# A graph layer's prologue on one core: order of the table stores, place of the bt2 add, zeroing of the ring

**Trace summary.** The page is one execution under the profiler, slowest core; times in us unless marked ns, Lnnn a source line. Parts: engine busy times, 40 slices in busy tenths (PEclk is TensorE's granted clock), DMA queues, the critical chain, the costliest instruction groups (busy, mean ns, idle before and its releaser), DMA issues.

```text
span 1671.2 us, 45769 instructions
## 1 busy us (share of the span) xinstructions
PE 1266.1 (76%) x12304; PEld 1095.7 (66%) x12305; DVE 1296.6 (78%) x6314; ACT 791.3 (47%) x2648; POOL 1201.6 (72%) x1260
## 2 busy tenths in 40 slices
PE   7747888766777666665789788788888788788884
PEld 6635555544455555555688787787778787787783
DVE  7889998888888887876567777687777677777776
ACT  5633233322223232223466666566666556566663
POOL 4277777777777777777777777777777777777770
PEclk9979889899888888887899999999999989899996
DMA  7675555555555555555666666676666666667662
GB/s 187 205 209 154 153 153 156 152 149 149 151 150 151 151 150 151 151 150 152 186 206 202 184 196 197 182 205 191 186 204 190 201 183 196 194 187 204 184 201 51
DMA packets 218610, 290.63 MB, mean 174 GB/s; under 512 B 45658, under 2 KB 165806, under 8 KB 218258
## 3 DMA queue, kind: packets, MB, share of 16 engines
q0 software_dynamic: 59328, 162.08, 34.2%
q1 hardware_dynamic: 158132, 126.30, 26.8%
q10 hardware_dynamic: 992, 0.33, 0.1%
HBM read 272.29 MB, written 15.64 MB: 172 GB/s over the span
## 4 chain that ended last, share of the span: by engine, by line
POOL 46%; issue 20%; DVE 11%; DMA 10%; PE 8%; SPq 1%; ACT 1%; DVEq 1%; POOLq 1%; ACTq 0%
POOL region L908 46%; DMA parts<-slot_rows 5%; DMA region<-node_table,idx_stage 3%; PE psum L568 3%; PE psum L543 2%; DMA idx_stage<-src_idx 1%; DVE relu_dot L553 1%; DVE psum L548 1%; DVE onehotT L527 1%; DVE parts L585 1%; PE psum L598 0%; SPq L731 0%; DVEq L1587 0%; DVE parts L584 0%; PE psum L630 0%
## 5 line engine op out<-in xcount | busy, mean ns | idle before, releaser
L908 POOL DMA_INDIRECT region<-node_table,idx_stage x1236 | 1182.2, 956 | 408.9 <-issue 401.2
L568 PE MATMUL psum<-weighted,region 128*128 128x128 f32 x2488 | 387.7, 305 | 0.6 <-DVE aggrT L572 0.6
L543 PE MATMUL psum<-b_window,onehotT 128*128 128x128 bf16 x3708 | 288.6, 234 | 114.7 <-DVE onehotT L527 114.3
L558 ACT ACTIVATE weight<-score,be_bc 128x4 f32<-128x4 f32 x310 | 92.0, 297 | 579.7 <-DVE relu_dot L553 578.9
L562 ACT ACTIVATE weighted<-psum,weight 128x128 f32<-128x128 bf16 x1240 | 353.5, 368 | 16.2 <-PE psum L531 3.6
L568 PEld LDWEIGHTS psum<-weighted,region 128*128 128x128 f32 x2488 | 343.1, 214 | 0.7 <-ACT weighted L562 0.7
L543 PEld LDWEIGHTS psum<-b_window,onehotT 128*128 128x128 bf16 x3708 | 243.1, 105 | 131.6 <-issue 107.8
L553 DVE SCALAR_TENSOR_TENSOR relu_dot<-psum,we_bc 128x128 bf16<-128x128 f32 x1240 | 286.4, 287 | 12.4 <-DVE psum L548 1.3
L548 DVE TENSOR_TENSOR psum<-psum,region 128x512 f32<-128x512 f32 x310 | 213.6, 689 | 73.4 <-SPq L756 73.0
L590 PE MATMUL psum<-parts 128*128 128x500 bf16 (+2 forms) x340 | 111.3, 388 | 122.7 <-DVE parts L585 112.2
L598 PE MATMUL psum<-parts 128*128 128x256 bf16 x1176 | 199.7, 280 | 1.9 <-ACT weighted L562 1.8
(11 more groups left out here) (193 smaller groups left out, 1637.9 us busy)
## 6 DMA issues: line engine op xcount, KB each, us to landing
node_bc<-node_rows SPq DMA_DIRECT2D x312, 128.0 KB
b_window<-b_table SPq DMA_DIRECT2D x312, 96.0 KB
parts<-slot_rows SPq DMA_DIRECT2D x50, 512.0 KB
region<-node_table,idx_stage POOLq DMA_INDIRECT x1236
parts<-node_table SPq DMA_DIRECT2D x50, 128.0 KB
b_table<-parts SPq DMA_DIRECT2D x7, 672.0 KB, 5.8
node_table<-h_all SPq DMA_DIRECT2D x7, 448.0 KB, 3.2
node_table<-aggrT SPq DMA_DIRECT2D x7, 448.0 KB, 3.8
```

Of the source, the lines that this page charges most:

```text
L543: last = eng.matmul(ps_z[i][:, t, :], onehotT[:, i, t, :], b_window[:, window, k, :], start=(k == 0), stop=(k == 2))
L568: last = eng.matmul(ps_sum, ring[:, slot * TILES + t, D:2 * D], weighted[:, i, t, :], start=(t == 0), stop=(t == TILES - 1))
L908: pool.indirect_dma_start(out=ring[:, k * TILES + t, :], out_offset=None, in_=table[:, :], in_offset=bass.IndirectOffsetOnAxis(ap=idx_stag ...
```

**Timings so far.**

- time, median of 3 runs: 1676.5 us (1675.06 to 1679.21)
- profiled execution: own time: 1673.16 us
- profiled execution: span: 1671.2 us
- busy: PE, VectorE (DVE), ScalarE (ACT), GpSimd (POOL): 76%, 78%, 47%, 72%
- chain that ended last: POOL 46%, issue 20%, DVE 11%, DMA 10%, PE 8%
- DMA: mean 174 GB/s

**Task.**

```python
h = jax.nn.relu(_ln(x @ W1 + b1, g1, bt1))
h_src = h[row]                                   # row = src, col = dst
ef = jnp.concatenate([h_src, h[col]], axis=1)
edge_weights = jax.nn.sigmoid(jax.nn.relu(ef @ We1 + be1) @ We2 + be2)[:, 0]
aggr = jax.ops.segment_sum(edge_weights[:, None] * h_src, col, num_segments=n)
gate = jax.nn.sigmoid(jnp.concatenate([h, aggr], axis=-1) @ Wg + bg)
h_new = gate * aggr + (1.0 - gate) * h
layer = _ln(h_new, g2, bt2)
x = _layernorm(x + layer, axis=-1, eps=1e-05)
```

**Change tried.** The table rows of the last step are stored in the same loop as the others, ahead of the edge lists' stores; the pads of the tables are stored before them all. VectorE adds the last step's a after the lists' minimum alone; the local numbers, the maximum and the span of each group follow it. The lists and what is made of them change places within the region, so that the first four groups of gathers can start before the local node numbers are stored; two more slots are freed once all b stores and the local numbers have landed. POOL adds bt2 to x for the seven blocks of the tail only; for each pair VectorE adds it in the edge loop, an operation more per pair. The last two ring slots are zeroed by ScalarE instead of VectorE. Two semaphores are merged into one that only counts.

```diff
--- before.py
+++ after.py
@@ -94,7 +94,7 @@
     PAIRS = 21
     PAIR_GROUPS = 7
     FIRST_PAIR_GROUP = EDGE_GROUPS - PAIRS * PAIR_GROUPS
-    PAIR_STEPS = 18
+    PAIR_STEPS = 19
     NEWTON = 3
     REST_STEPS = 12
     SEED = float(0x5f3759df)
@@ -130,10 +130,10 @@
 
         region = sb("region", [P, SLOTS * TILES * 2 * D])
         src_rows = region[0:ROWS, 0:RW].bitcast(i32)
-        dst_rows = region[0:ROWS, RW:2 * RW].bitcast(i32)
-        local_rows = region[0:ROWS, 0:RW // 2].bitcast(bf16)
+        dst_rows = region[0:ROWS, 3 * RW:4 * RW].bitcast(i32)
+        local_rows = region[0:ROWS, 2 * RW:2 * RW + RW // 2].bitcast(bf16)
         src_rows_f = region[0:ROWS, 2 * RW:3 * RW]
-        dst_rows_f = region[0:ROWS, 3 * RW:4 * RW]
+        dst_rows_f = region[0:ROWS, RW:2 * RW]
         ring = region[:, :].rearrange("p (t f) -> p t f", f=2 * D)
         gates = region[:, 0:BLOCKS * P]
 
@@ -364,7 +364,6 @@
         b_loaded = [sem(f"b_loaded{i}") for i in range(WINDOWS)]
         groups_ready = sem("groups_ready")
         slots_free = sem("slots_free")
-        pool_turn = sem("pool_turn")
         local_rows_stored = sem("local_rows_stored")
         onehot_psum = sem("onehot_psum")
         onehotT_set = sem("onehotT_set")
@@ -421,7 +420,8 @@
         pair_normed = sem("pair_normed")
         pair_staged = sem("pair_staged")
         pair_stored = sem("pair_stored")
-        norm_turn = sem("norm_turn")
+        turn_begun = sem("turn_begun")
+        ring_zeroed = sem("ring_zeroed")
 
         gate_psum = sem("gate_psum")
         gate_set = sem("gate_set")
@@ -683,40 +683,39 @@
                 sp.dma_start(dst_bc[:, :], v.rearrange("(o f) -> o f", o=1).to_broadcast([P, n])).then_inc(late_params_in, 16)
             sp.dma_start(wg_sb[:, :, :], Wg.rearrange("(c k) f -> k c f", c=2)).then_inc(late_params_in, 16)
 
-            tab = table[0:BLOCKS * P, :].rearrange("(b p) f -> p b f", p=P)
-
-            def store_table(i):
-                sp.wait_ge(h_set, i + 1)
-                sp.dma_start(steps(tab, i)[:, :, D:2 * D], steps(h_all, i)).then_inc(table_stored, 16)
-                sp.wait_ge(a_set, i + 1)
-                sp.dma_start(steps(tab, i)[:, :, 0:D], steps(a_all, i)).then_inc(table_stored, 16)
-
-            with sp.Fori(0, STEPS - 1) as i:
-                store_table(i)
-
-            sp.wait_ge(cols_out, 4)
-            for half in range(2):
-                c = CHUNK_TILES + half * STAGED
-                sp.dma_start(idx_stage[:, half, :], src_idx[:, c:c + STAGED]).then_inc(idx_staged[half], 16)
-            sp.sem_inc(slots_free, AHEAD)
-
-            sp.wait_ge(first_set, 2)
-            sp.dma_start(first_row[0:1, LAG:LAG + GROUPS], first_int[0:ROWS, :]).then_inc(rows_in, 16)
-            sp.dma_start(first_dram[0:1, :].rearrange("o (p g) -> (o p) g", g=RG), least[0:ROWS, :]).then_inc(bc_moved, 16)
-            sp.wait_ge(span_set, 1)
-            sp.dma_start(more_row[0:1, :], span_int[0:ROWS, :]).then_inc(rows_in, 16)
-            sp.wait_ge(extremes_set, 2)
-            sp.dma_start(node_rows[0:ROWS, :], local_rows).then_inc(local_rows_stored, 16)
-            store_table(STEPS - 1)
-            sp.wait_ge(bc_moved, 16)
-            sp.dma_start(first_bc[:, :], first_dram[0:1, :].to_broadcast([P, GROUPS])).then_inc(bc_in, 16)
-
             sp.wait_ge(spread_zeroed, 1)
             for i in range(2):
                 sp.dma_start(b_table[(BLOCKS + i) * P:(BLOCKS + i + 1) * P, :].rearrange("p (k f) -> p k f", k=3), onehot[:, 0:3, :]).then_inc(b_padded, 16)
             sp.dma_start(node_rows[ROWS:ROWS + 1, 0:B_AHEAD * GE].rearrange("o (a n) -> (o a) n", n=P), onehot[0:B_AHEAD * TILES, 0, :]).then_inc(b_padded, 16)
             sp.dma_start(table[BLOCKS * P:(UNITS + 1) * P, :].rearrange("(b p) f -> p b f", p=P),
                          weighted[:, 0, :, :].rearrange("p (b t) n -> p b (t n)", b=2)).then_inc(b_padded, 16)
+            tab = table[0:BLOCKS * P, :].rearrange("(b p) f -> p b f", p=P)
+
+            def store_table(i):
+                sp.wait_ge(h_set, i + 1)
+                sp.dma_start(steps(tab, i)[:, :, D:2 * D], steps(h_all, i)).then_inc(table_stored, 16)
+                sp.wait_ge(a_set, i + 1)
+                sp.dma_start(steps(tab, i)[:, :, 0:D], steps(a_all, i)).then_inc(table_stored, 16)
+
+            with sp.Fori(0, STEPS) as i:
+                store_table(i)
+
+            sp.wait_ge(cols_out, 4)
+            for half in range(2):
+                c = CHUNK_TILES + half * STAGED
+                sp.dma_start(idx_stage[:, half, :], src_idx[:, c:c + STAGED]).then_inc(idx_staged[half], 16)
+            sp.sem_inc(slots_free, SLOTS // 2)
+
+            sp.wait_ge(extremes_set, 1)
+            sp.dma_start(node_rows[0:ROWS, :], local_rows).then_inc(local_rows_stored, 16)
+            sp.wait_ge(first_set, 2)
+            sp.dma_start(first_dram[0:1, :].rearrange("o (p g) -> (o p) g", g=RG), least[0:ROWS, :]).then_inc(bc_moved, 16)
+            sp.dma_start(first_row[0:1, LAG:LAG + GROUPS], first_int[0:ROWS, :]).then_inc(rows_in, 16)
+            sp.wait_ge(span_set, 1)
+            sp.dma_start(more_row[0:1, :], span_int[0:ROWS, :]).then_inc(rows_in, 16)
+            sp.wait_ge(bc_moved, 16)
+            sp.dma_start(first_bc[:, :], first_dram[0:1, :].to_broadcast([P, GROUPS])).then_inc(bc_in, 16)
+
             b_tab = b_table[0:BLOCKS * P, :].rearrange("(b p) (k f) -> p b k f", p=P, k=3)
             for i in range(STEPS):
                 sp.wait_ge(lo_set, i + 1)
@@ -737,6 +736,7 @@
                 sp.wait_ge(b_stored[i], 16 * len(range(i, STEPS, B_STEPS)))
             sp.wait_ge(table_stored, 32 * STEPS)
             sp.wait_ge(local_rows_stored, 16)
+            sp.sem_inc(slots_free, AHEAD - SLOTS // 2)
             sp.sem_inc(groups_ready, LEAD - 1)
             for g in range(B_AHEAD):
                 load_window(CHUNK_GROUPS + g, g)
@@ -888,14 +888,13 @@
 
 
             pool.wait_ge(late_params_in, 16 * LATE_PARAMS)
-            with pool.Fori(0, STEPS) as i:
-                pool.wait_ge(xT_psum, i + 1)
-                pool.tensor_tensor(steps(x_all, i), steps(x_all, i), step_bc(bt2_bc), ALU.add).then_inc(xb_set, 1)
-
+            for i, last_step in ((0, 1), (1, STEPS)):
+                pool.wait_ge(xT_psum, last_step)
+                of = rest_blocks(x_all, i)
+                pool.tensor_tensor(of, of, bt2_bc[:, :].unsqueeze(1).to_broadcast([P, REST_BLOCKS[i][1], D]), ALU.add).then_inc(xb_set, 1)
 
             pool.wait_ge(table_stored, 32 * STEPS)
             pool.wait_ge(cols_T, 8)
-            pool.wait_ge(local_rows_stored, 16)
 
             def gather_group(r, k):
                 half, c = k // HALF, (k % HALF) * TILES
@@ -903,7 +902,7 @@
                     pool.wait_ge(idx_staged[half], (r + 1) * 16)
 
                 pool.wait_ge(slots_free, r * SLOTS + (k + 1))
-                pool.sem_inc(pool_turn, 1)
+                pool.sem_inc(turn_begun, 1)
                 for t in range(TILES):
                     pool.indirect_dma_start(
                         out=ring[:, k * TILES + t, :], out_offset=None, in_=table[:, :],
@@ -1002,6 +1001,9 @@
             with act.Fori(0, STEPS) as i:
                 act.activation(aggrT[:, ds(i * W, W)], hT_all[:, ds(i * W, W)], ACT.Copy, scale=-1.0).then_inc(aggr_begun, 1)
 
+
+            act.wait_ge(span_set, 1)
+            act.activation(region[:, 3 * RW:4 * RW], hT_all[:, 0:RW], ACT.Copy, scale=0.0).then_inc(ring_zeroed, 1)
 
             act.wait_ge(late_params_in, 16 * LATE_PARAMS)
             act.preload_act_table(ACT.Sigmoid)
@@ -1259,6 +1261,7 @@
             pe.sem_inc(sum_psum, LEAD - 3)
             pe.wait_ge(ident_bf_set, 1)
             pe.wait_ge(edge_ready, 1)
+            pe.wait_ge(ring_zeroed, 1)
 
             def sum_group(at, k):
                 pe.wait_ge(weighted_set, at(k))
@@ -1487,19 +1490,21 @@
                     dve.wait_ge(dst_loaded, 16 * LIST_DMAS)
                     by_group = dst_rows.rearrange("p (g e) -> p g e", e=GE)
                     dve.tensor_reduce(least[0:ROWS, :], by_group, AX, ALU.min).then_inc(first_set, 1)
-                    dve.tensor_reduce(greatest[0:ROWS, :], by_group, AX, ALU.max).then_inc(extremes_set, 1)
-                    dve.wait_ge(extremes_set, 1)
-                    dve.tensor_copy(first_int[0:ROWS, :], least[0:ROWS, :]).then_inc(first_set, 1)
-                    dve.wait_ge(src_cast, 1)
-                    dve.tensor_tensor(local_rows.rearrange("p (g e) -> p g e", e=GE), by_group,
-                                      least[0:ROWS, :].unsqueeze(2).to_broadcast([ROWS, RG, GE]), ALU.subtract).then_inc(extremes_set, 1)
-                    dve.tensor_tensor(span_int[0:ROWS, :], greatest[0:ROWS, :], least[0:ROWS, :], ALU.subtract).then_inc(span_set, 1)
                 if i >= 0:
 
                     if i == 0:
                         dve.wait_ge(params_in, 16 * PARAMS)
                     dve.wait_ge(a_psum, i + 1)
```

(26 more changed lines are left out.)

**Forecast.** The gather queue was taken to bound the kernel: POOL issues 1236 gathers, nearly without other waits. Terms 3.2 + 2 - 0.3 = about 5 us gave 1671.3 us, range 1667.5 to 1674.5.

**After the run.** New time over old: 0.9963, so close to no change.

| | before | after |
|---|---|---|
| time, median of 5 runs | 1675.31 us (1674.06 to 1679.21) | 1668.58 us (1667.58 to 1670.41) |
| profiled execution: own time, span | 1673.16 us, 1671.2 us | 1670.41 us, 1668.4 us |

The ratio is 0.9963, with a 95% interval of 0.9948 to 0.9979: faster by 0.37%, 6.2 us by the ratio and 6.7 us by the medians. The profiled executions differ by 2.8 us only: that of before was faster than any of the five timed runs in the table, that of after is the slowest of its five. What one pair of traces shows is therefore less than the whole.

A forecast was written before the change was run, and what follows sets the result against it.

The forecast's parts named there:

- the first, the 3.2 us: Prologue: with POOL's seven bt2 adds cut to two small ones, VectorE is no longer held up; 3.2 us gained.
- The second term: Stores and slots before the edge loop: b stores land earlier, so the 17th gather waits less; 2 us gained.
- the early first gather: Start of gathers: first gather moves from 73.53 to about 65 us, mostly lost again at the 17th, awaiting b stores.
- The zeroing: Ring slots zeroed by ScalarE: keeps the first sums from turning into the next wait; no size of its own given.
- The tail's: Tail of the kernel: the adds of bt2 there cost 0.3 us.
- the rival that the gain comes late: Late in the kernel: the moved 21 adds or the seven adds' place in POOL's order changed something; no chance given.

**Why the time fell, by somewhat more than forecast.**

The forecast was 1671.3 us, about 5 us less: 3.2 for VectorE no longer held up by POOL's adds, 2 for the new order of stores and slots, 0.3 lost in the tail. (From the 1676.5 us known then these 4.9 us give 1671.6, not 1671.3; nothing hangs on the difference.) Measured were 1668.58 us, 6.7 us less than 1675.31 (ratio 0.9963, 0.9948 to 0.9979), inside the range of 1667.5 to 1674.5.

**The main cause** is that POOL no longer adds bt2 to all of x in the prologue. That part alone, on the kernel before, took the time from 1675.87 to 1669.92 us (ratio 0.9969); all the rest of the change without it only to 1673.59 us (ratio 0.9990, 0.9978 to 1.0003). How that part acts, as far as the traces show it: POOL's seven adds of 2.1 us each stop VectorE's shifts and normalisations, and these stand on the path to the first edge group. In two traces of the kernel before VectorE lost 4.4 and 9.0 us by that, in the changed kernel 0.8 us. That such a loss is paid at the end was shown with POOL's program unchanged: 11.2 us of added work of VectorE in the prologue moved the 25th gather, from which POOL hardly waits, by 10.4 us, the end of the last gather by 10.6 us, and the time by 0.62%, 10.4 us (6.0 to 14.4).

The traces also show how the two engines meet. A shift that takes 0.17 us elsewhere began at 27.25 us together with an add of POOL and ended at 29.36, 2.11 us later, and the two normalisations behind it took 4.21 us, the length of two adds. With adds of one block, 0.42 us each, the same two took 0.97 us. VectorE's statistics and its adds from PSUM took the same time beside POOL's work as without it (1.08 to 1.09 us for an add). The Trainium skill's page "SBUF — State Buffer" states, under "Who interferes with whom", that VectorE and GpSimd share one pair of ports, that the instruction issued second is blocked for the whole of the first, and that this concerns VectorE instructions with two SBUF inputs (beside a GpSimd instruction that reads SBUF) or in a two-port mode, not those with at most one SBUF input outside such a mode. This case's traces agree, with 2.11 us for a shift, which has two SBUF inputs, beside adds of 2.1 us, and 1.08 to 1.09 us for the adds from PSUM beside them and without them; that the normalisations, with one input of full size, ran in a two-port mode is not shown by any trace.

**The term that came out too small**, if any, is the first, the 3.2 us. It was read from one trace, in which POOL's adds began at 28.13 us and met VectorE in one place (4.4 us). For that trace the reading was right: from VectorE's third add of b1 to its last normalisations the prologue took 30.6 us, and 27.3 us in a kernel with the changed prologue and the same granted clock, 3.3 us less. But a second trace of the same kernel, with a start at 27.25 us, shows four meetings, 9.0 us of hold-up and a prologue 5.7 us longer. Where two engines meet by chance, one trace gives one draw, and that the sum still came within 2 us owes something to luck. With the bt2 part alone the time fell by 5.2 us (3.0 to 7.4), an interval that holds 3.2 too. The starts of the 25th gather show less, 0.9 us against the first trace and 4.1 us against the second; 1.5 us of the difference is a stretch of lower clock that only the trace of the bt2 part alone had.

**The second term**, 2 us, fits: the new order without the bt2 part measured 1.7 us (from 3.7 us faster to 0.5 us slower). Pairs of traces with like prologues agree: with the bt2 part in both the 25th gather moved from 104.17 to 102.22 us, and without it, at 9.0 and 8.3 us of hold-up, from 108.24 to 106.24 us. The forecast that most of the early first gather would be lost again held too: the first gather moved from 73.53 to 65.44 us (forecast: about 65), the 17th from 94.94 to 92.14 us, with 3.90 us of waiting for slots that are freed behind the b stores. Freeing all six groups of slots at once took that wait away and put 2.13 us before the 25th gather; the time stayed (1669.34 us).

**The zeroing** by ScalarE was said to keep the first sums from becoming the next wait. It does, by little as far as one trace shows: with VectorE zeroing again the 25th gather waited 0.56 us instead of 0.30, in an execution whose prologue was about 1 us ahead.

**The tail's** 0.3 us for 21 adds on VectorE was not measured for itself. From the end of the last gather to the end of the kernel the eleven traces took 34.5 to 39.5 us, on average 36.6 us without these adds and 36.7 us with them, so 0.3 us cannot be seen there. It is small beside what that part gave.

**What stays open.** With POOL's work cut into 49 short adds the hold-up was 2.0 us and the 25th gather early (103.58 us), yet the kernel took 1679.74 us (ratio 1.0008), with executions from 1670 to 1685 us; only one of the shorter ones was traced. By the account above it should have gained, so something in that kernel is not explained. And six extra adds of POOL cost about as much beside the normalisations (1671.17 us) as ahead of them (1671.90 us), though only the former held VectorE up much in the trace, by 3.6 us against 1.2. Either POOL's work has a price besides the hold-up, or the spread of the executions hides the difference; which of the two was not shown.

That spread is large: from the 25th gather to the end the eleven traces took 1561.5 to 1568.8 us, though POOL hardly waits up to the last gather. This also bears on the rival that the gain comes late, from VectorE adding bt2 pair by pair: the stretch took 1565.0 us on average in the four traces in which POOL adds bt2 to all of x, and 1565.4 us in the seven in which VectorE adds it. There is no sign of a late gain, but with such a spread one of 2 or 3 us would not show. The hold-up's share in the 5.2 us is known no better than the 3.3 to 5.7 us by which the two traces of before had the longer prologue.

**What to carry to other kernels.**

A long elementwise instruction on GpSimd beside VectorE's chain can stop VectorE for its whole length, as the adds of 2.1 us did here; look in the timeline for VectorE instructions that take several times their usual duration and end with a GpSimd one, and move such work to where VectorE has slack, even if VectorE then does it itself. A transfer that starts earlier is worth only as much as the next thing that it waits for has moved: follow the first, the 17th and the 25th gather, not the first alone. Where the cost comes from two engines meeting, take more than one trace before sizing it.

**What the runs showed of the hardware.**

- TensorE's granted clock early in the prologue differs between executions: between 19 and 24 us it was 1.00 (all at 2.4 GHz) in both traces of before and 0.66 in that of the changed kernel, with 0.50 (1.2 GHz) from 20 to 23 us; seven x transposes took 1.70 us there instead of 0.93. PE had stood idle alike before it, for 3.27 and 3.26 us. Over all eleven traces it was 1.00 in three (one of them with the changed prologue) and 0.66 to 0.76 in eight; why is not known. In the first pair of traces VectorE's third add of b1 therefore began at 24.39 us, not at 22.89, which took some 1.5 us from the gain at that point:

```profile
24.39 1.09 DVE L1482 TENSOR_TENSOR h_all<-psum,b_bc 128x896 f32<-128x896 f32 x1 [2.45 <-PE psum L1194]
```

- The hold-up comes in whole instructions of the other engine: 4.21 and 4.22 us for two normalisations in three traces, 2.37 and 2.38 us for the same two where one add of POOL stood in the way.
